# An attention layer on one core: query copies and norm halves on GpSimd and ScalarE, three intermediates kept in PSUM, a new order of the work

## The chip, the core and the metric

The kernel runs on one core of a Trainium2 chip. The metric is device time in microseconds from one launch to its end. A profile of one execution tells what TensorE (PE, with its weight loads as PEld), VectorE (DVE), ScalarE (ACT), GpSimd (POOL), and the DMA queue of SyncE (SP) did in it.

## What is computed

For 8 sequences of 512 rows of 512 numbers the kernel computes `x + ln(attention(ln(x)))`. There are 16 query heads of 64 and one shared key and value head; queries and keys are scaled to length 1; a null key and value is prepended; a bias that a small network draws from the distance of two rows is added, and the mask is causal. Cut to what matters:

```python
xn = ln(x, g_norm)
q = (xn @ Wq).reshape(b, n, HEADS, DIM_HEAD).transpose(0, 2, 1, 3)
k, v = split(xn @ Wkv)                       # one head, null key and value in front
q = l2norm(q) * q_scale
k = l2norm(k) * k_scale
sim = einsum('bhid,bjd->bhij', q, k) * 8.0 + bias      # then the causal mask
attn = softmax(sim)
out = einsum('bhij,bjd->bhid', attn, v)
return x + ln(out.reshape(b, n, 1024) @ Wout, g_out)
```

## The kernel before

**Tiling.** A batch is one sequence: 4 tiles `t` of 128 rows, and 8 pairs `p` of heads. Products that need the precision are made of halves: a number is split in a high half and the rest, and the products hi*hi, hi*lo and lo*hi are summed in PSUM. So each query tile, each block of probabilities, each scaled output has a copy (high half) and a subtraction (low half).

**Runs and steps.** One run per pair: `run(b, p)`, 15 steps in `ORDER`, the same on every engine, each engine executing its own instructions in order. In run `p` the scores of pair `p + 1` are made (8 tiles, `scores` on PE), `add_bias` (DVE) moves each from one of three PSUM banks `ps_s` to `pr` and takes the minimum, the ACT line L1005 makes exponentials and their sums, `high_half` (ACT) and `low_half` (POOL, L1123) write the two halves of a head's probabilities to `hl`, SP transposes them to `pt`, and `weigh_values` (PE) multiplies pair `p - 1` with the values in one of two banks `ps_ob`. `pr` holds one pair, so the bias of the next pair waits for `low_half` of the same head.

**Fills.** Into four places of each run the table `FILL` puts further PE work, each in one of three banks `ps_g` taken in turn (`g_use`, `claim`): `xt` (transposed rows of the next batch), `q0`, `q1` (query projections, 8 tiles a batch), `kv`, `nul`, `kvn`, `nn`, `kt` (keys, values, null scores), `rn` (norms spread over 64 rows), `pnt`, and `c` (output projection, 4 tiles a batch). A bank is free for its next user when `g_drained` was raised for it (`done`). What other engines do for a fill stands in `DVE_STAGES`, `ACT_STAGES`, `POOL_STAGES`: steps counted from that fill. `EVICTS`, `DN_AT` to `LO_AT`, `QB_AT` are steps within a run; a value of 15 or more means the next run.

**Lines that the change touches.**

- Queries: ACT squares a query tile (L963) and copies it from PSUM to `qf` (L965), which frees the bank. DVE sums the squares (L1329) and bounds the sums from below (`qssg`, L1331). POOL raises them to the power -0.5 (`rq`, L1055). DVE multiplies `qf` by `rq` (L1335), ACT rounds it to the high half in `qn` (L956), DVE subtracts (L1342, `low_q`). SP transposes `qn` to `qa`; DVE copies the upper 64 partitions of `qa` to `qb` (L1451) at step `QB_AT`.
- Norms: `denominators` (POOL, L1119) adds the null weight, `invert` (DVE) takes the reciprocal, makes its high half (L1419) and its low half (L1421) in the tail of `hl[0]`, which travel with the next pair's transposition of head 0 (`turn_probs` waits for `parts_made`).
- Outputs: `rn` puts the norms into a bank, ACT copies them to `rb` (L971), DVE multiplies `ps_ob` by `rb` into `rb` (L1407, `scale_out`; this frees `ps_ob`), ACT makes the high half `ot_hi` (L1016), DVE the low half (L1411, `low_out`).
- Result rows: DVE takes mean and variance of a `c` bank, writes centred rows times the gain to `og` (L1356; this frees the bank), POOL makes the reciprocal deviation `crs`, DVE finishes in `res` (L1362), SP stores.

## Time and profile before

| | us |
|---|---|
| median of 3 runs (lowest, highest) | 1268.84 (1257.57, 1269.52) |
| the profiled execution, device time | 1271.63 |
| its span, first to last instruction | 1269.8 |
| busy in it: PE / DVE / ACT / POOL | 952.2 / 955.5 / 717.2 / 602.3 |
| mean granted TensorE clock | 0.843 of 2.4 GHz |

Register, branch, semaphore and DMA-issuing instructions don't count as busy. An idle stretch of an engine is put down to the instruction whose semaphore ended it. PE's ends are modelled, so its busy time is not work at its peak. A DVE instruction that is held while it executes counts as busy.

### The profile page before, as it was taken

The numbers are of one execution on the slowest core, as the hardware profiler recorded it, in microseconds if no ns is written. First come the engines' busy times: TensorE is split into PE (matmuls) and PEld (weight loads), VectorE is DVE, ScalarE is ACT, GpSimd is POOL, SyncE is SP. The second block draws the span as 40 slices with busy tenths as digits, with TensorE's granted clock in tenths as the row PEclk, the third lists the DMA queues.
The fourth block names the chain that finished last, engine by engine and source line by source line (L and its number), as shares of the span: only waits on it lengthen the run. The fifth ranks groups of instructions, "written<-read, shape, count | busy, mean of one in ns | idle before, by whom it ended". The sixth has DMA issues, their size and how long they took to land. (4 is left out here: it accounts for less than half of the span.)

```text
span 1269.8 us, 21995 instructions
## 1 busy us (share of the span) xinstructions
PE 952.2 (75%) x5984; PEld 626.1 (49%) x5984; DVE 955.5 (75%) x2161; ACT 717.2 (56%) x1665; POOL 602.3 (47%) x679
## 2 busy tenths in 40 slices
PE   0647568688777888678777788778787788779668
...
GB/s 170 47 12 130 226 177 135 112 169 151 142 127 156 126 161 137 110 146 163 132 129 136 133 151 148 115 155 149 131 134 134 147 139 151 133 152 168 174 139 59
DMA packets 447290, 174.82 MB, mean 138 GB/s; under 512 B 413144, under 2 KB 413664, under 8 KB 447216
## 3 DMA queue, kind: packets, MB, share of 16 engines
...
## 5 line engine op out<-in xcount | busy, mean ns | idle before, releaser
L1123 POOL TENSOR_TENSOR hl<-pr,hl 128x1280 f16<-128x1280 f32 x128 | 341.5, 2668 | 205.1 <-ACT hl L1035 204.8
L1005 ACT ACTIVATE pr<-pr,mn 128x512 f32<-128x512 f32 (+3 forms) x512 | 284.7, 558 | 266.9 <-DVE mn L1400 264.6
L1400 DVE CUSTOM_DVE_ANT_0 pr<-ps_s,tb,nsn 128x512 f32<-128x512 f32 (+3 forms) x512 | 267.5, 546 | 128.5 <-PE ps_s L779 100.5
L778 PE MATMUL ps_s<-ka,qa 128*128 128x512 f16 (+3 forms) x512 | 178.4, 353 | 218.2 <-DVE mn L1400 178.1
L778 PEld LDWEIGHTS ps_s<-ka,qa 128*128 128x128 f16 x512 | 52.6, 103 | 326.8 <-DVE mn L1400 201.9
L795 PE MATMUL ps_o<-pt,v 128*64 128x256 f16 (+1 forms) x2304 | 173.2, 305 | 4.8 <-issue 4.8
L779 PE MATMUL ps_s<-kb,qb 65*128 65x512 f16 (+3 forms) x512 | 175.5, 353 | 0.0
L1035 ACT ACTIVATE hl<-pr 128x1280 f16<-128x1280 f32 x128 | 161.4, 1261 | 1.4 <-DMA pt<-hl 0.7
L1055 POOL TENSOR_TENSOR rq<-qssg,half 128x8 f32<-128x8 f32 x64 | 105.7, 1652 | 109.1 <-DVE qssg L1331 109.1
L795 PEld LDWEIGHTS ps_o<-pt,v 128*64 128x64 f16 x2304 | 125.1, 131 | 56.2 <-issue 45.0
L716 PE MATMUL ps_g<-wq_hi,xt_hi 128*128 128x512 f32 x256 | 114.0, 446 | 0.0
L826 PE MATMUL ps_g<-wo_hi,ot_hi 128*128 128x512 f32 x256 | 113.3, 443 | 0.8
L826 PE MATMUL ps_g<-wo_lo,ot_hi 128*128 128x512 f32 x256 | 107.0, 418 | 0.0
L826 PE MATMUL ps_g<-wo_hi,ot_lo 128*128 128x512 f32 x256 | 106.7, 417 | 0.0
L716 PE MATMUL ps_g<-wq_lo,xt_hi 128*128 128x512 f32 x256 | 104.4, 408 | 0.0
L716 PE MATMUL ps_g<-wq_hi,xt_lo 128*128 128x512 f32 x256 | 104.1, 407 | 0.0
L1451 DVE COPY qb<-qa 64x1024 f16<-64x1024 f16 x64 | 98.9, 1545 | 0.0
L1005 ACT ACTIVATION_READ_ACCUMULATOR pr<-pr,mn 128x1 f32 x512 | 97.5, 190 | 0.0
L1016 ACT ACTIVATE ot_hi<-rb 128x512 fp32r<-128x512 f32 x64 | 40.2, 629 | 80.8 <-DVE rb L1407 80.8
L1419 DVE TENSOR_SCALAR hl<-rr 128x8 f16<-128x8 f32 x64 | 67.2, 1050 | 12.5 <-DMA pt<-hl 3.7
L1335 DVE TENSOR_TENSOR qf<-qf,rq 128x512 f32<-128x512 f32 x64 | 61.0, 953 | 8.0 <-POOL rq L1055 8.0
L1411 DVE TENSOR_TENSOR ot_lo<-rb,ot_hi 128x512 fp32r<-128x512 f32 x64 | 51.6, 806 | 18.2 <-ACT ot_hi L1016 16.6
...
## 6 DMA issues: line engine op xcount, KB each, us to landing
...
```

Of the source, the lines that this page charges most:

```text
L716: mm = pe.matmul(bank, *pairs[i], start=i == 0, stop=i == 2 * n - 1)
L778: pe.matmul(o, qa[p % 2][:, h, rows], ka[:, 0:S_N[t]], start=True, stop=False)
L779: pe.matmul(o, qb[p % 2][:, h, rows], kb[0:DH + 1, 0:S_N[t]], start=False, stop=True).then_inc(qk_ps, 1)
L795: mm = pe.matmul(bank[h * DH:(h + 1) * DH, q * P:(q + n) * P], v[:, half_v, kb_, :], blocks, start=s == 0 and kb_ == 0 and i == 0, stop=s ...
L826: pe.matmul(bank[:], o[:, q, rows], w[:, q, :], start=q == 0 and w is wo_hi and o is ot_hi, stop=False)
L1005: act.activation(e, e, ACT.Exp, bias=mn[:, s, t:t + 1], scale=-1.0, accum_out=rs[:, s, t:t + 1]).then_inc(exp_done, 1)
L1035: act.activation(hl[h][:, 0:S_ALL], pr[:, h, :], ACT.Copy).then_inc(ph_made, 1)
L1055: pool.tensor_tensor(dst, src, half[:, 0:width], ALU.pow).then_inc(ready, 1)
L1123: pool.tensor_tensor(hl[h][:, S_ALL:2 * S_ALL], pr[:, h, :], hl[h][:, 0:S_ALL], ALU.subtract).then_inc(pl_made, 1)
L1400: dve.tensor_tensor_reduce(pr[:, h, S_AT[t]:S_AT[t] + S_N[t]], ps_s[i % SBANKS][:, 0:S_N[t]], tb[p % 2][:, h, off:off + S_N[t]], 1.0, nsn[ ...
L1419: dve.tensor_scalar(rr_parts[:, 0], rr[:, 2 * p:2 * p + 2, :], RSCALE, None, ALU.mult).then_inc(rhi_made, 1)
L1451: dve.tensor_copy(qb[qp % 2][0:DH], qa[qp % 2][0:DH]).then_inc(qb_ready, 1)
```

## The change

- The copy `qa` to `qb` goes from DVE, step 10, to POOL, step 6 (`copy_high_queries`).
- The lower bound on the squared norms (`qssg`) goes from DVE to POOL, ahead of the power.
- The high half of the reciprocal norms goes from DVE to ACT (`high_norms`, step 7 of the next run), the low half to POOL (`low_norms`). Their scale factor moves into the denominators: one more POOL multiplication by a constant tile `shrink` (`denominators`), undone in `pnt`.
- ACT's copy of the query tile to `qf` is gone; DVE multiplies from the PSUM bank into `qf`. The bank is now freed by that multiplication, not by ACT's copy.
- `scale_out` writes its product back to `ps_ob`; `ot_hi` and `ot_lo` are made from there. `ps_ob` is freed by `low_out`, not by `scale_out`; `rb` is free earlier.
- The centred rows stay in the `c` bank instead of `og`; the last instruction of a result row reads PSUM and frees the bank.
- `FILL`, `EVICTS`, the stage tables and the steps are drawn anew. The stage tables are left out below.

```diff
--- before.py
+++ after.py
...
 FILL = {
-    0: [[('rn', 6, -1)], [], [('rn', 7, -1)], [('c', 0, -1), ('c', 1, -1)]],
-    1: [[('c+', 0, -1)], [('xt', 0, 1)], [('xt', 1, 1), ('c+', 1, -1)], [('c', 2, -1), ('c+', 2, -1)]],
-    2: [[('xt', 2, 1), ('c', 3, -1)], [('c+', 3, -1)], [('xt', 3, 1)], [('rn', 0, 0)]],
-    3: [[('nul', 0, 1), ('nul+', 0, 1), ('rn', 1, 0)], [('q0', 0, 1)], [('q0+', 0, 1), ('rn', 2, 0)], [('kv', 0, 1)]],
-    4: [[('nn', 0, 1)], [('kv+', 0, 1)], [('q0', 1, 1), ('q0+', 1, 1)], [('rn', 3, 0), ('kvn', 0, 1)]],
-    5: [[('q0', 2, 1), ('q0+', 2, 1)], [('q0', 3, 1)], [('q0+', 3, 1)], [('q1', 0, 1), ('q1+', 0, 1)]],
-    6: [[('rn', 4, 0)], [], [], [('q1', 1, 1), ('q1+', 1, 1), ('kt', 0, 1)]],
-    7: [[('rn', 5, 0)], [], [('q1', 2, 1), ('q1+', 2, 1)], [('q1', 3, 1), ('pnt', 0, 0), ('q1+', 3, 1)]],
+    0: [[('rn', 6, -1)], [('pnt', 0, -1)], [('rn', 7, -1)], [('c', 0, -1)]],
+    1: [[('c+', 0, -1)], [('xt', 0, 1), ('c', 1, -1)], [('c+', 1, -1), ('xt', 1, 1)], [('c', 2, -1), ('c', 3, -1)]],
+    2: [[('c+', 2, -1)], [('xt', 2, 1), ('c+', 3, -1)], [('xt', 3, 1)], [('rn', 0, 0)]],
+    3: [[('rn', 1, 0), ('nul', 0, 1), ('q0', 0, 1)], [('nul+', 0, 1)], [('q0+', 0, 1), ('rn', 2, 0)], [('nn', 0, 1)]],
+    4: [[], [('kv', 0, 1), ('kv+', 0, 1)], [('q0', 1, 1), ('q0+', 1, 1)], [('kvn', 0, 1)]],
+    5: [[('q0', 2, 1), ('q0+', 2, 1), ('rn', 3, 0)], [('q0', 3, 1)], [('q0+', 3, 1)], [('q1', 0, 1), ('q1+', 0, 1), ('rn', 4, 0)]],
+    6: [[], [], [], [('kt', 0, 1), ('q1', 1, 1), ('q1+', 1, 1)]],
+    7: [[], [], [('rn', 5, 0), ('q1', 2, 1), ('q1+', 2, 1)], [('q1', 3, 1), ('q1+', 3, 1)]],
...
-ROWS_IN_RUN = {0: (0, 1), 2: (2, 3), 1: ()}
+ROWS_IN_RUN = {0: (1,), 2: (2, 3), 1: (0,)}
...
-STORES_IN_RUN = {1: ((), (0, 1)), 2: ((), (3,)), 3: ((2,), ())}
+STORES_IN_RUN = {1: ((), (0, 1)), 2: ((), (3,)), 3: ((), (2,))}
...
 EVICTS = {
-    0: [(6, -1, 6), (7, -1, 11)],
+    0: [(6, -1, 8), (7, -1, 13)],
...
-    3: [(0, 0, 0), (1, 0, 6)],
-    4: [(2, 0, 3)],
-    5: [(3, 0, 8)],
-    6: [(4, 0, 6)],
-    7: [(5, 0, 11)],
+    3: [(0, 0, 0), (1, 0, 4)],
+    4: [(2, 0, 1)],
+    5: [(3, 0, 7)],
+    6: [(4, 0, 4)],
+    7: [(5, 0, 8)],
...
-DN_AT = [12]
+DN_AT = [9]
...
-RR_AT = [20]
-PNAT_AT = [18]
-HI_AT = [7, 17]
-LO_AT = [5, 15]
+RR_AT = [19]
+PNAT_AT = [24]
+HI_AT = [7, 16]
+LO_AT = [5, 18]
+RH_AT = [22]
+RL_AT = [21]
...
-QB_AT = 10
+QB_AT = 6
...
+        shrink = sb("shrink", [P, 2 * T])
...
-        og = sb("og", [P, D])
-        ksq, kh = og[:, 0:T * DH].rearrange("p (t d) -> p t d", t=T), og[:, T * DH:].rearrange("p (t d) -> p t d", t=T)
+        ksq, kh = sb("ksq", [P, T, DH])[:], sb("kh", [P, T, DH])[:]
...
             def store(b, t):
...
-                sp.wait_ge(res_made, at(b, T, t + 1))
+                drained(sp, b, "c", t)
...
         def _(pe):
...
                 if s == 0:
...
-                    wait(pe, on_made, at(b, PAIRS, p - OBANKS + 1))
+                    wait(pe, o_drained, at(b, PAIRS, p - OBANKS + 1))
...
                 elif name in ("q0", "q1") and s == 1:
...
-                    act.wait_ge(qf_ready, at(b, 2 * T, T * c + i + 1))
+                    drained(act, b, name, i)
...
-                    wait(act, qn_ready, n - 1)
-                    act.activation(qf[:, i % 2], rows, ACT.Copy).then_inc(done, 1)
                 elif name == "rn":
...
-                    wait(act, o_drained, at(b, PAIRS, i))
+                    wait(act, on_made, at(b, PAIRS, i))
...
                 elif name == "pnt":
...
-                    act.activation(pnt[0:H, :], bank[0:H, :], ACT.Copy)
-                    act.activation(pnt[Q:Q + H, :], bank[0:H, :], ACT.Copy).then_inc(pnh_made, 1)
+                    act.activation(pnt[0:H, :], bank[0:H, :], ACT.Copy, scale=1.0 / RSCALE)
+                    act.activation(pnt[Q:Q + H, :], bank[0:H, :], ACT.Copy, scale=1.0 / RSCALE).then_inc(pnh_made, 1)
...
             def run(b, p):
...
-                            act.activation(ot_hi[:, i, :], rb[:], ACT.Copy).then_inc(oh_made, 1)
+                            act.activation(ot_hi[:, i, :], ps_ob[i % OBANKS][:], ACT.Copy).then_inc(oh_made, 1)
...
+                    for d in due(RH_AT, b, p, step):
+                        high_norms(*d)
                     for d in due(PN_AT, b, p, step):
...
+            def high_norms(b, p):
+                act.wait_ge(rr_ready, at(b, PAIRS, p + 1))
+                turned(act, b, p, 0)
+                act.activation(rr_parts[:, 0], rr[:, 2 * p:2 * p + 2, :], ACT.Copy).then_inc(rhi_made, 1)
             def high_half(b, p, h):
...
         def _(pool):
...
+            pool.memset(shrink[:], 1.0 / RSCALE).then_inc(consts, 1)
...
             def root(dst, src, width, ready):
...
                     if s == 0:
+                        pool.wait_ge(qss_made, n + 1)
+                        pool.sem_inc(pool_passed, 1)
+                        pool.tensor_scalar(qssg[:, i % 2, :], qss[:, i % 2, :], 1e-24, None, ALU.max).then_inc(qssg_made, 1)
...
             def denominators(b, p):
...
-                pool.tensor_tensor(den[:, s:s + 2, :], rs[:, s:s + 2, :], pn[:, s:s + 2, :], ALU.add).then_inc(den_ready, 1)
+                pool.tensor_tensor(den[:, s:s + 2, :], rs[:, s:s + 2, :], pn[:, s:s + 2, :], ALU.add).then_inc(sum_ready, 1)
+                pool.wait_ge(sum_ready, at(b, PAIRS, p + 1))
+                pool.tensor_tensor(den[:, s:s + 2, :], den[:, s:s + 2, :], shrink[:].rearrange("p (h t) -> p h t", h=2), ALU.mult
+                                   ).then_inc(den_ready, 1)
+            def low_norms(b, p):
+                pool.wait_ge(rhi_made, at(b, PAIRS, p + 1))
+                pool.tensor_tensor(rr_parts[:, 1], rr[:, 2 * p:2 * p + 2, :], rr_parts[:, 0], ALU.subtract).then_inc(parts_made, 1)
+            def copy_high_queries(b, p):
+                qa_turned(pool, b, p)
+                pool.sem_inc(pool_passed, 1)
+                wait(pool, biased, at(b, 64, 8 * (p - 1)))
+                pool.sem_inc(pool_passed, 1)
+                pool.tensor_copy(qb[p % 2][0:DH], qa[p % 2][0:DH]).then_inc(qb_ready, 1)
...
             def low_half(b, p, h):
...
                     for d in due(LO_AT, b, p, step):
...
+                    if step == QB_AT and pair(b, p + 2)[0] is not None:
+                        copy_high_queries(*pair(b, p + 2))
+                    for d in due(RL_AT, b, p, step):
+                        low_norms(*d)
                     for d in due(PNAT_AT, b, p, step):
...
             def null_key():
...
-                    dve.wait_ge(qss_made, n + 1)
-                    dve.tensor_scalar(qssg[:, i % 2, :], qss[:, i % 2, :], 1e-24, None, ALU.max).then_inc(qssg_made, 1)
...
-                drained(dve, b, f"q{c}", i)
+                wait(dve, qn_ready, n - 1)
...
-                dve.tensor_tensor(qf[:, i % 2], qf[:, i % 2],
-                                  rq[:, i % 2, :].unsqueeze(2).broadcast_to([P, HC, DH]), ALU.mult).then_inc(qf_ready, 1)
+                dve.tensor_tensor(qf[:, i % 2], bank[:, :].rearrange("p (h d) -> p h d", h=HC),
+                                  rq[:, i % 2, :].unsqueeze(2).broadcast_to([P, HC, DH]), ALU.mult).then_inc(done, 1)
...
             def low_q(b, c, i):
...
-                    wait(dve, res_made, at(b, T, t))
-                    if t == 0:
-                        dve.wait_ge(kn_ready, min(b + 2, B) if isinstance(b, int) else b + 2)
-                    dve.scalar_tensor_tensor(og[:], bank[:], cmv[:, t % 2, 0:1], gout_row[:], ALU.subtract, ALU.mult
-                                             ).then_inc(done, 1)
+                    dve.scalar_tensor_tensor(bank[:], bank[:], cmv[:, t % 2, 0:1], gout_row[:], ALU.subtract, ALU.mult
+                                             ).then_inc(og_made, 1)
...
-                drained(dve, b, "c", t)
+                dve.wait_ge(og_made, at(b, T, t + 1))
...
-                dve.scalar_tensor_tensor(res[t % 2][:], og[:], crs[:, t % 2, :], res[t % 2][:], ALU.mult, ALU.add).then_inc(res_made, 1)
+                dve.scalar_tensor_tensor(res[t % 2][:], bank[:], crs[:, t % 2, :], res[t % 2][:], ALU.mult, ALU.add).then_inc(done, 1)
...
             def fill_stage(name, i, b, s):
...
                 elif name == "pnt":
...
-                    dve.tensor_tensor(pnt[2 * Q:2 * Q + H, :], bank[0:H, :], pnt[0:H, :].bitcast(F32), ALU.subtract).then_inc(done, 1)
+                    dve.scalar_tensor_tensor(pnt[2 * Q:2 * Q + H, :], bank[0:H, :], 1.0 / RSCALE, pnt[0:H, :].bitcast(F32), ALU.mult, ALU.subtract
+                                             ).then_inc(done, 1)
                 elif name == "c":
...
             def scale_out(b, p):
...
-                dve.tensor_tensor(rb[:], ps_ob[p % OBANKS][:], rb[:], ALU.mult).then_inc(on_made, 1)
+                dve.tensor_tensor(ps_ob[p % OBANKS][:], ps_ob[p % OBANKS][:], rb[:], ALU.mult).then_inc(on_made, 1)
...
             def low_out(b, p):
...
-                dve.tensor_tensor(ot_lo[:, p, :], rb[:], ot_hi[:, p, :].bitcast(F32), ALU.subtract).then_inc(o_drained, 1)
+                dve.tensor_tensor(ot_lo[:, p, :], ps_ob[p % OBANKS][:], ot_hi[:, p, :].bitcast(F32), ALU.subtract).then_inc(o_drained, 1)
...
             def invert(b, p):
...
-                turned(dve, b, p, 0)
-                wait_apart(rr_ready, at(b, PAIRS, p + 1))
-                dve.tensor_scalar(rr_parts[:, 0], rr[:, 2 * p:2 * p + 2, :], RSCALE, None, ALU.mult).then_inc(rhi_made, 1)
-                wait_apart(rhi_made, at(b, PAIRS, p + 1))
-                dve.scalar_tensor_tensor(rr_parts[:, 1], rr[:, 2 * p:2 * p + 2, :], RSCALE, rr_parts[:, 0], ALU.mult, ALU.subtract
-                                         ).then_inc(parts_made, 1)
...
             def run(b, p):
...
-                    if step == QB_AT and pair(b, p + 2)[0] is not None:
-
-                        qb_, qp = pair(b, p + 2)
-                        qa_turned(dve, qb_, qp)
-                        dve.tensor_copy(qb[qp % 2][0:DH], qa[qp % 2][0:DH]).then_inc(qb_ready, 1)
...
```

## Rows read from the trace of the kernel before

**Rows 1.** The page's first part: busy time, share of the span, instructions of each engine.
```profile
PE 952.2 (75%) x5984; PEld 626.1 (49%) x5984; DVE 955.5 (75%) x2161; ACT 717.2 (56%) x1665; POOL 602.3 (47%) x679
```

**Rows 2.** Busy time by stretch (columns as in the header): batches 2 to 7, single runs, the last batch.
```profile
core 0: us, PE busy (x) PEld busy (x) DVE busy (x) ACT busy (x) POOL busy (x), PEclk, DMA share, GB/s
251.50:1114.40 862.90, 683.15 (x4423) 455.00 (x4424) 682.08 (x1560) 511.11 (x1213) 432.27 (x486) 0.86 0.59 141
...
695.90:716.40 20.50, 15.56 (x93) 9.72 (x94) 15.58 (x31) 12.61 (x30) 9.20 (x11) 0.75 0.55 145
...
1114.40:1216.20 101.80, 78.45 (x549) 49.50 (x550) 79.46 (x185) 63.13 (x155) 50.76 (x53) 0.80 0.72 166
```

**Rows 3.** Waits from 251.5 to 1114.4 us: who, for whom: us, times, longest.
```profile
PE ps_s L778 <- DVE mn L1400: 126.8, 75, 4.6
...
PE ps_s L778 <- ACT kb L1025: 33.9, 7, 4.9
...
PE ps_g L708 <- DVE xs L1259: 16.4, 12, 1.8
```

**Rows 4.** Groups by line, whole span: busy us, mean ns | idle before; DVE lines that move away.
```profile
L1451 DVE COPY qb<-qa 64x1024 f16<-64x1024 f16 x64 | 98.9, 1545 | 0.0
L1419 DVE TENSOR_SCALAR hl<-rr 128x8 f16<-128x8 f32 x64 | 67.2, 1050 | 12.5 <-DMA pt<-hl 3.7
L1421 DVE SCALAR_TENSOR_TENSOR hl<-rr,hl 128x8 f16<-128x8 f32 x64 | 36.2, 566 | 9.9 <-DVE hl L1419 8.6
L1331 DVE TENSOR_SCALAR qssg<-qss 128x8 f32<-128x8 f32 x64 | 24.3, 380 | 2.2
```

**Rows 5.** Timeline at 687 us: start, us, engine, line.
```profile
687.45 2.65 POOL L1123 TENSOR_TENSOR hl<-pr,hl 128x1280 f16<-128x1280 f32 x1 [0.99 <-ACT hl L1035]
...
687.52 2.60 DVE L1419 TENSOR_SCALAR hl<-rr 128x8 f16<-128x8 f32 x1
```

**Rows 6.** Single lines: duration in ns, shortest/median/longest, first and last start.
```profile
L1451 DVE COPY qb<-qa x64: 410/1816/2326, 121.5 to 1215.2; 64x1024 f16<-64x1024 f16 x64
...
L1419 DVE TENSOR_SCALAR hl<-rr x64: 171/187/2612, 148.8 to 1231.4; 128x8 f16<-128x8 f32 x64
```

**Rows 7.** Groups by line: DVE lines that change their operands' place, and their nearest of kin.
```profile
L1335 DVE TENSOR_TENSOR qf<-qf,rq 128x512 f32<-128x512 f32 x64 | 61.0, 953 | 8.0 <-POOL rq L1055 8.0
...
L1411 DVE TENSOR_TENSOR ot_lo<-rb,ot_hi 128x512 fp32r<-128x512 f32 x64 | 51.6, 806 | 18.2 <-ACT ot_hi L1016 16.6
...
L1407 DVE TENSOR_TENSOR rb<-ps_o,rb 128x512 f32<-128x512 f32 x64 | 44.0, 687 | 4.3 <-PE ps_o L795 2.8 <-ACT rb L971 0.9
...
L1362 DVE SCALAR_TENSOR_TENSOR res<-og,crs,res 128x512 f32<-128x512 f32 x32 | 37.2, 1164 | 12.9 <-POOL crs L1055 7.3 <-DMA res<-x 4.0 <-issue 1.3
...
L1356 DVE SCALAR_TENSOR_TENSOR og<-ps_g,cmv,gout_row 128x512 f32<-128x512 f32 x32 | 24.0, 751 | 1.1
```

**Rows 8.** Groups by line: POOL's and ACT's nearest rows to what they gain or lose.
```profile
L1123 POOL TENSOR_TENSOR hl<-pr,hl 128x1280 f16<-128x1280 f32 x128 | 341.5, 2668 | 205.1 <-ACT hl L1035 204.8
...
L965 ACT ACTIVATE qf<-ps_g 128x512 f32<-128x512 f32 x64 | 37.7, 589 | 0.2 <-DVE qn L1342 0.2
...
L1119 POOL TENSOR_TENSOR den<-rs,pn 128x8 f32<-128x8 f32 x64 | 18.6, 291 | 45.6 <-ACT pn L1030 45.6
...
L1030 ACT ACTIVATE pn<-dn 128x8 f32<-128x8 f32 x64 | 13.1, 204 | 13.1 <-POOL dn L1113 12.8
```

**Rows 9.** Waits over the whole span: on a transposition, and on a freed `c` bank.
```profile
PE ps_g L708 <- DVE og L1356: 6.2, 6, 1.2
...
ACT hl L1035 <- DMA pt<-hl: 0.7, 1, 0.7
```

**Rows 10.** Timeline at 682 us: one query tile's copy and its product.
```profile
682.02 0.59 ACT L965 ACTIVATE qf<-ps_g 128x512 f32<-128x512 f32 x1
...
686.58 0.69 DVE L1335 TENSOR_TENSOR qf<-qf,rq 128x512 f32<-128x512 f32 x1 [0.43 <-POOL rq L1055]
```

**Rows 11.** Groups by line: a DVE line left as it is, with two inputs in SBUF.
```profile
L1342 DVE TENSOR_TENSOR qn<-qf,qn 128x512 f16<-128x512 f32 x64 | 43.9, 686 | 1.4 <-ACT qn L956 1.4
```

More of the change, by code:

```diff
@@ L93 @@
     'kv+': [-3],
-    'kvn': [2, 6],
+    'kvn': [-1, 4],
     'nn': [3],
@@ L97 @@
     'xt': [-7, -3, 5],
-    'c+': [3, 5],
-    'q0+': [2, 7, 10],
+    'c+': [2, 6],
+    'q0+': [3, 7, 9],
     'q1+': [2, 6, 8],
-    ('c+', 1): [-1, 5],
-    ('xt', 1): [-7, -5, 3],
-    ('q0+', 0): [2, 7, 11],
+    ('c+', 1): [0, 4],
+    ('xt', 1): [-8, -3, 5],
+    ('q0+', 0): [2, 7, 13],
     ('q0+', 1): [3, 7, 8],
-    ('c+', 3): [2, 4],
+    ('c+', 3): [2, 3],
+    ('q1+', 0): [1, 6, 8],
+    ('xt', 0): [-7, -2, 4],
+    ('q0+', 2): [4, 9, 14],
+    ('q1+', 1): [1, 3, 9],
+    ('q1+', 3): [2, 3, 8],
+    ('c+', 2): [2, 5],
 }
 ACT_STAGES = {
-    'kv+': [-1],
-    'nul+': [-1],
-    'kvn': [-2],
-    'pnt': [-1],
-    'xt': [3],
-    'q0+': [0, 7],
-    'q1+': [1, 5],
-    'rn': [0],
-    ('xt', 2): [3],
-    ('q0+', 2): [-2, 6],
-    ('xt', 3): [2],
-    ('q1+', 2): [1, 7],
-    ('xt', 0): [-4],
-    ('rn', 0): [-2],
-    ('rn', 5): [0],
-    ('q1+', 1): [1, 8],
+    'kv+': [3],
+    'nul+': [0],
+    'kvn': [0],
+    'pnt': [-4],
+    'xt': [2],
+    'q0+': [-1, 7],
+    'q1+': [-1, 7],
+    'rn': [-1],
+    ('xt', 2): [2],
+    ('q0+', 2): [-2, 10],
+    ('xt', 3): [0],
+    ('q1+', 2): [0, 5],
+    ('xt', 0): [2],
+    ('rn', 0): [0],
+    ('rn', 5): [-3],
+    ('q1+', 1): [1, 6],
     ('q0+', 0): [0, 8],
+    ('rn', 6): [-1],
+    ('q1+', 3): [-1, 7],
 }
 POOL_STAGES = {
-    'kvn': [2],
+    'kvn': [-4],
     'xt': [-11],
-    'c+': [-1],
-    'q0+': [-2, 6],
-    'q1+': [1, 4],
-    ('q0+', 0): [3, 8],
-    ('q1+', 0): [1, 21],
-    ('q1+', 1): [1, 8],
-    ('q0+', 2): [0, 7],
+    'c+': [-2],
+    'q0+': [-1, 6],
+    'q1+': [-1, 4],
+    ('q0+', 0): [0, 11],
+    ('q1+', 0): [3, 20],
+    ('q1+', 1): [2, 14],
+    ('q0+', 2): [2, 11],
     ('c+', 1): [0],
     ('xt', 1): [-9],
-    ('q0+', 1): [-2, 8],
-    ('c+', 2): [0],
+    ('q0+', 1): [0, 7],
+    ('c+', 2): [-2],
 }
-DN_AT = [12]
+DN_AT = [9]
 PN_AT = [14]
 DEN_AT = [14]
-RR_AT = [20]
-PNAT_AT = [18]
-HI_AT = [7, 17]
-LO_AT = [5, 15]
+RR_AT = [19]
[4 more added lines that the diff above has]
+RL_AT = [21]
 KT_AT = 14
-QB_AT = 10
+QB_AT = 6
 OL_LAG = 1
@@ L421, in build @@
         qk_ps = sem("qk_ps"); biased = sem("biased"); exp_done = sem("exp_done")
-        dn_ready = sem("dn_ready"); pn_ready = sem("pn_ready"); den_ready = sem("den_ready"); rr_ready = sem("rr_ready"); rhi_made = sem("rhi_made"); parts_made = sem("parts_made"); pick_made = sem("pick_made"); rn_read = sem("rn_read")
+        dn_ready = sem("dn_ready"); pn_ready = sem("pn_ready"); den_ready = sem("den_ready"); rr_ready = sem("rr_ready"); sum_ready = sem("sum_ready"); rhi_made = sem("rhi_made"); parts_made = sem("parts_made"); pick_made = sem("pick_made"); rn_read = sem("rn_read")
         ph_made = sem("ph_made"); pl_made = sem("pl_made"); pnat_ready = sem("pnat_ready")
@@ L661, in _ @@
         def _(pe):
-            pe.wait_ge(consts, 4)
+            pe.wait_ge(consts, 5)
             pe.wait_ge(id_made, 2)
@@ L945, in fill_stage @@
                     wait(act, kss_made, at(b, 1, 0))
-                    wait(act, res_made, at(b, T, -T))
                     act.activation(ksq, bank[:, :].rearrange("p (t n) -> p t n", t=T)[:, :, 0:DH],
@@ L1050, in _ @@
                                pattern=[[-1, P]], channel_multiplier=1).then_inc(id_made, 1)
[L1051 removed]
+            pool.wait_ge(consts, 5)
             def root(dst, src, width, ready):
@@ L1164, in _ @@
             dve.wait_ge(net_in, 16 * 3)
-            dve.wait_ge(consts, 4)
+            dve.wait_ge(consts, 5)
             dve.tensor_scalar(row_g0, row_g0, -1.0, None, ALU.mult).then_inc(gains, 1)
@@ L1280, in keys @@
                     return
-                wait(dve, res_made, at(b, T, -T))
                 dve.wait_ge(rk_ready, at(b, 1, 1))
```

3 lines of the change are left out of this document (1 added, 2 removed).

## The prediction, made before the changed kernel ran

> **What bounds the kernel now.** Start with the page's busy times: PE and DVE are busy for equal shares, 952.2 and 955.5 of 1269.8 us, ACT and POOL well behind [rows 1]. No engine is full, so the next question is who waits for whom where the work repeats. Batches 2 to 7 take 862.9 us, 48 runs of 17.98 us; in a mean run PE is busy for 14.23 us, DVE for 14.21 us, ACT for 10.6, POOL for 9.0 [rows 2]. PE's idle 3.74 us of a run are almost all explained by three waits: 126.8 us for score banks that `add_bias` on DVE has not yet emptied, 33.9 us for the mask row of ACT at the start of a batch, 16.4 us for normalised rows of DVE [rows 3]. Divided by 48 that is 2.64, 0.71 and 0.34 us. So DVE, in its strict order, holds PE up by 2.98 us in a run, and PE is not far from being the bound itself.
>
> Then ask what DVE does in its 14.2 us. The copy `qa` to `qb` takes 1545 ns in the mean, the high half of 8 numbers per row 1050 ns [rows 4]. The same instructions also run in 410 and 171 ns, with medians of 1816 and 187 [rows 6]. The timeline tells why: `low_half` on POOL starts at 687.45 and lasts 2.65 us; the high half on DVE starts 0.07 us later, lasts 2.60 us and ends with it [rows 5]. DVE was not working, it was held. The excess over the shortest run is 98.9 - 64 x 0.410 = 72.7 us for the one and 67.2 - 64 x 0.171 = 56.3 us for the other. The Trainium skill ("SBUF — State Buffer", section "Who interferes with whom") says that POOL and DVE share a pair of SBUF ports as an exclusive lock, whoever is first, that copies, `tensor_scalar` and operations with two inputs in SBUF need it, and that one with a single SBUF input outside the two-port modes doesn't; by that rule the trace agrees.
>
> **The change, part by part.**
>
> DVE loses four lines: 98.9 + 67.2 + 36.2 + 24.3 = 226.6 us [rows 4]. Three more lines read a PSUM bank where they read two SBUF tiles: the query product, the low output half, the result row. They now take 953, 806 and 1164 ns; their nearest kin, one input in PSUM and one in SBUF, takes 687 ns, and the kin of the result row 751 [rows 7]. That gives 61.0 + 51.6 + 37.2 - (64 + 64) x 0.687 - 32 x 0.751 = 37.8 us. The bounds are 0 (the hold-ups come from where they stand, and stay) and these 37.8; I take the latter, since L1407 and L1356 already have the new operands. Writing to PSUM instead of SBUF (`scale_out`, centred rows) is not in the trace for such a DVE operation; between 0 and, if it cost as much as a second pass of the tile, 96 x 0.7 = 67 us, I take 0, near the equal times of the lines with one operand there. DVE: -264, or 4.13 us in each of 64 runs; its 14.21 become 10.1.
>
> ACT loses 64 copies of 589 ns, 37.7 us, and gains 64 conversions like L1030, 64 x 0.204 = 13.1 us [rows 8]: -24.6, off the path that I follow. It also gets a wait: `high_norms` waits for DVE's reciprocal, and behind it on ACT stand the exponentials of head 1. DVE makes the reciprocal at its step 4 and ACT waits at step 7, after the exponentials of head 0, for which DVE must have passed step 4 already; so I cost it at nothing, and at most 0.2 us a run, the reciprocal behind the last bias of head 0: 13 us.
>
> POOL gains the copy and three small operations a run (lower bound, multiplication in the denominators, low norm half). The small ones are like L1119: 3 x 64 x 0.291 = 56 us [rows 8]. A copy on POOL doesn't occur. From above, the two-input `low_half` does 1280 elements in 2.67 us, so 1024 in 2.13 us; from below, half of that for one input, 1.07 us. I take 1.3, nearer to the lower end: 83 us, with bounds 68 and 136. POOL goes from 602 to about 741 us (bounds 726 and 794), 11.2 us a run. 
>
> What stands behind these on POOL? `low_norms` waits for ACT, with the null scores and denominators queued behind it; those need the last bias of the run, later still. In `QB_AT` order the copy comes right after `low_half` of head 0 and ahead of `low_norms`, and the transposition of head 0 on SP's queue waits for `parts_made`. So that transposition leaves some 1.3 + 0.3 us later, and with it SP's next bias load. Nothing waits for it today: the only wait for a transposition on ACT is 0.7 us in all [rows 9], and PE reads the result more than a run later. If this cover were gone, the cost would be 64 x 1.6 = 102 us.
>
> PSUM banks are held longer. A query bank was free at 682.61, when ACT's copy ended; the product ends at 687.27 [rows 10], 4.66 us later. A `c` bank is held for one more DVE instruction and POOL's `crs`, about 1.5 us; `ps_ob` for ACT's and DVE's halves, about 2 us. With three banks `g` and 30 uses a batch a bank comes round every 144 / 10 = 14.4 us, and PE's present waits for a `c` bank are 6.2 us in all [rows 9]. The new `FILL` parts the two `c` tiles of run 0, and `EVICTS` puts the two ends of pair 0 and the product into its bank four steps apart. I take 0 to 24 us (32 `c` tiles, half of them 1.5 us late) and put in 0.
>
> **The sum.** DVE has 4.13 us less to do in a run, but PE can give back at most the 2.98 us that DVE makes it wait. DVE would then stand at 10.1 of about 16 us, 63% instead of 79%; PE at 14.2 of 16, 89%. Hand-overs between the two don't vanish at such a load, so I leave a third, 1.0 us a run, and count 2.0 us: 64 x 2.0 = 128 us. A run of 16.0 us is above the last batch, which has no projections of queries and takes 101.8 / 7 = 14.5 us [rows 2]; so this floor isn't reached. The profiled execution took 1271.6 us, its span 1269.8, the median of the runs is 1268.8: 1271.6 - 128 = 1143.6, and 2.8 less to compare with medians: 1141. I say 1140.
>
> **The rivals.**
>
> PE gives back all 2.98 us, and works faster. The granted clock has a mean of 0.86 in batches 2 to 7, and 0.75 in run 0 [rows 2], where PE waits most, so part of the time at 1.2 GHz may go with the waits. 64 x 2.98 = 191 gives 1078; if the clock rose to 0.93, 14.23 x (1 - 0.86 / 0.93) x 64 = 69 more, 1009. Half of that: 1044. Against it: POOL and ACT hand-overs stay. 1040 to 1095, chance 0.22.
>
> POOL takes the gain back. POOL's share of a 16 us run goes from 50 to 70%, and DVE keeps operations that POOL can hold, `low_q` with two inputs in SBUF, 64 x 686 ns, unhindered today [rows 11]. If each met POOL half-way through a `low_half`, 1.33 us, that were 85 us, and as much again if the new copy or a power stood ahead of the product of the same tile: 170 of the 264 us return, and 94 x 2.0 / 4.13 = 46 us remain: about 1223. For it speaks that the present order leaves `low_q` alone only by its place, and that every place is new. The Trainium skill ("Perfetto Trace Analysis", section "Optimizing Scalar/DVE Operations") warns that offloading between these two engines might not help since they share a port; the trace agrees on the sharing. 1190 to 1255, chance 0.16.
>
> Nothing comes of it. DVE's relief turns into DVE idling, since PE waits for something in the same place: `low_half` before the next bias, or the mask row's 33.9 us [rows 3]. Against it: the DVE waits are the longest of PE's. 1256 to 1282, chance 0.06.
>
> Slower, by the banks. If PE waited out the 4.66 us at a query bank in 32 of 64 tiles, that were 149 us, and the whole 128 are gone from 28 tiles on. With all 64 tiles the time were 1141 + 298 = 1439, with 40 of them 1327. Against it: the product must be over 14 us late by the order before its bank is wanted. Chance 0.05.
>
> **How the numbers follow.** The forecast, 1095 to 1190 us around 1140, has a chance of 0.51, the others 0.22, 0.16, 0.06 and 0.05. A range for 8 in 10 takes most of the two neighbours: 1060 to 1225. Measurements of this kernel tell about 1% from no change; faster by more than that: 0.51 + 0.22 + 0.16 less a little for the bounds of the POOL case, 0.88; within 1%: 0.07; slower: 0.05.
>
> **What the profile after would show.** Right, if L1419, L1421, L1331 and L1451 are gone from DVE and its busy time is near 690 us; if the DVE product, low half and result row take about 690, 690 and 750 ns; if POOL is near 740 us; if PE's waits for `add_bias` fall by more than half. The clock step is right if the mean granted clock passes 0.86 over all. Wrong, if PE's long waits name freed `ps_g` banks (the slower case), if `low_q` swells from 0.69 us to over 1.5 (the POOL case), or if DVE idles while PE still waits for the same lines.

## The result, and the profile after

The changed kernel takes 1208.2 us in the median (1205.3 to 1211.1 in 4 runs), the kernel before on the same chip 1263.2 (1256.8 to 1269.5): a ratio of 0.957, 95% interval 0.949 to 0.964. It is faster by 55 us, where 128 were forecast. The time lies within the range of the prediction, but outside the forecast's own bounds (1095 to 1190) and inside those of the rival in which POOL takes the gain back (1190 to 1255). The direction held, the size didn't.

Busy times over the whole span (page of the kernel after, part 1), to be held against [rows 1]:

```profile
PE 936.0 (78%) x5984; PEld 616.6 (51%) x5984; DVE 740.1 (61%) x1905; ACT 693.3 (58%) x1665; POOL 692.5 (58%) x936
```

DVE lost 215 us of work. The stretch that answers to batches 2 to 7 in [rows 2], and run 0 of one batch (windows; after the stretch its length, then busy time and instructions by engine, granted clock, DMA share, GB/s):

```profile
233.30:1051.00 817.70, 674.91 (x4423) 451.34 (x4424) 523.25 (x1368) 493.71 (x1213) 501.73 (x680) 0.87 0.72 149
654.80:673.70 18.90, 13.10 (x87) 7.60 (x86) 10.39 (x26) 11.55 (x27) 11.44 (x17) 0.64 0.73 151
```

The 48 runs take 817.7 us instead of 862.9: 45 of the 66 us between the two spans (the profiled execution before lies at the upper end of its runs, 1271.6 us, the one after at the lower, 1205.5). Take PE's busy time from the length: PE is idle for 142.8 us there, before for 179.8. So PE got back 37.0 us of waiting and 8.2 us of busy time, the clock being 0.87 instead of 0.86. What PE waited for in this stretch (who, for whom: us, times, longest), to be read beside [rows 3]:

```profile
PE ps_s L788 <- DVE mn L1431: 62.5, 69, 5.6
PE ps_g L718 <- DVE xs L1295: 21.3, 12, 3.4
PE ps_s L788 <- ACT kb L1034: 17.2, 7, 2.5
PE ps_g L836 <- DVE xt_lo L1300: 9.1, 6, 1.5
PE ps_g L718 <- DVE res L1392: 8.2, 6, 1.4
PE ps_g L726 <- DVE qf L1368: 8.0, 11, 1.1
PE ps_g L745 <- ACT xs L947: 7.2, 6, 1.2
PE ps_s L788 <- POOL qb L1151: 4.5, 6, 0.8
PE ps_g L814 <- DVE qf L1368: 3.6, 6, 1.8
PE ps_g L814 <- DVE res L1392: 3.4, 6, 0.6
```

The long wait of before, for biases, is halved (126.8 to 62.5). The mask row's is halved too. But the list is longer. The wait for normalised rows grew (16.4 to 21.3), and so did the waits for `ps_g` banks that another line has yet to free: the rows that name `xt_lo`, `res` and `qf` add up to 32.3 us, where the old kernel waited 6.2 us in the same stretch, for `og`. The DVE and POOL lines that changed (groups by line: busy us, mean ns | idle before):

```profile
L1375 DVE TENSOR_TENSOR qn<-qf,qn 128x512 f16<-128x512 f32 x64 | 60.2, 950 | 26.0 <-ACT qn L965 25.9
L1295 DVE TENSOR_SCALAR xs<-xs,mv,rstd 128x512 f32<-128x512 f32 x32 | 47.1, 1471 | 0.9 <-POOL rstd L1070 0.9
L1442 DVE TENSOR_TENSOR ot_lo<-ps_o,ot_hi 128x512 fp32r<-128x512 f32 x64 | 44.2, 691 | 43.8 <-ACT ot_hi L1023 43.8
L1368 DVE TENSOR_TENSOR qf<-ps_g,rq 128x512 f32<-128x512 f32 x64 | 44.0, 687 | 30.0 <-POOL rq L1070 29.5
L1392 DVE SCALAR_TENSOR_TENSOR res<-ps_g,crs,res 128x512 f32<-128x512 f32 x32 | 23.8, 745 | 3.9 <-DMA res<-x 3.1 <-POOL crs L1070 0.7
L1151 POOL COPY qb<-qa 64x1024 f16<-64x1024 f16 x64 | 65.9, 1030 | 2.6 <-DMA qa<-qn 2.4 <-DVE mn L1431 0.2
```

### The profile page after: what moved, and what is told of

Same layout as the page of the kernel before. It is cut to its first block, busy times and chain, and to the rows that moved or that the text cites. A ratio compares the mean times of both kernels' runs of the same rounds, so it can differ in the third digit from the quotient of the medians.

```text
span 1203.7 us, 22061 instructions
## 1 busy us (share of the span) xinstructions
PE 936.0 (78%) x5984; PEld 616.6 (51%) x5984; DVE 740.1 (61%) x1905; ACT 693.3 (58%) x1665; POOL 692.5 (58%) x936
## 4 chain that ended last, share of the span: by engine, by line
PE 40%; issue 20%; DVE 17%; POOL 11%; ACT 7%; DMA 2%; DVEq 1%; POOLq 0%; SPq 0%; ACTq 0%
PE ps_g L726 14%; PE ps_g L836 11%; POOL hl L1155 5%; PE ps_o L805 4%; DVE pr L1431 4%; PE ps_s L788 4%; POOL rq L1070 4%; ACT pr L1012 4%; PE ps_s L789 3%; DVE qf L1368 1%; PE ps_g L718 1%; DVE cbn L1382 1%; POOL qb L1151 1%; DVE mn L1431 1%; PE ps_g L814 1%
## 5 line engine op out<-in xcount | busy, mean ns | idle before, releaser
L788 PE MATMUL ps_s<-ka,qa 128*128 128x512 f16 (+3 forms) x512 | 168.8, 338 | 121.7 <-DVE mn L1431 79.0
L805 PE MATMUL ps_o<-pt,v 128*64 128x256 f16 (+1 forms) x2304 | 164.5, 291 | 10.7 <-DMA pt<-hl 5.2
L789 PE MATMUL ps_s<-kb,qb 65*128 65x512 f16 (+3 forms) x512 | 168.6, 337 | 0.0
L805 PEld LDWEIGHTS ps_o<-pt,v 128*64 128x64 f16 x2304 | 117.4, 124 | 63.6 <-issue 53.9
L1070 POOL TENSOR_TENSOR rq<-qssg,half 128x8 f32<-128x8 f32 x64 | 114.8, 1793 | 5.3
L726 PEld LDWEIGHTS ps_g<-wq_hi,xt_hi 128*128 128x128 f32 x256 | 55.2, 216 | 46.4 <-DVE qf L1368 28.0
L1375 DVE TENSOR_TENSOR qn<-qf,qn 128x512 f16<-128x512 f32 x64 | 60.2, 950 | 26.0 <-ACT qn L965 25.9
L1442 DVE TENSOR_TENSOR ot_lo<-ps_o,ot_hi 128x512 fp32r<-128x512 f32 x64 | 44.2, 691 | 43.8 <-ACT ot_hi L1023 43.8
L1151 POOL COPY qb<-qa 64x1024 f16<-64x1024 f16 x64 | 65.9, 1030 | 2.6 <-DMA qa<-qn 2.4
L836 PEld LDWEIGHTS ps_g<-wo_hi,ot_hi 128*128 128x128 f32 x256 | 52.4, 205 | 23.2 <-DVE xt_lo L1300 10.8
```

The costliest lines, as they stand in the source:

```text
L726: mm = pe.matmul(bank, *pairs[i], start=i == 0, stop=i == 2 * n - 1)
L788: pe.matmul(o, qa[p % 2][:, h, rows], ka[:, 0:S_N[t]], start=True, stop=False)
L789: pe.matmul(o, qb[p % 2][:, h, rows], kb[0:DH + 1, 0:S_N[t]], start=False, stop=True).then_inc(qk_ps, 1)
L805: mm = pe.matmul(bank[h * DH:(h + 1) * DH, q * P:(q + n) * P], v[:, half_v, kb_, :], blocks, start=s == 0 and kb_ == 0 and i == 0, stop=s ...
L836: pe.matmul(bank[:], o[:, q, rows], w[:, q, :], start=q == 0 and w is wo_hi and o is ot_hi, stop=False)
L1070: pool.tensor_tensor(dst, src, half[:, 0:width], ALU.pow).then_inc(ready, 1)
```

## The experiments

A time is the median of its runs, with the lowest and highest; the ratio is to the kernel before on the same chip (medians 1263 to 1265 us), with its 95% interval. "The stretch" is always the 48 runs of six batches that correspond to the first window above.

### What stands between the kernel after and its forecast: the loop

Five times, 136 us apart, the timeline of the kernel after shows all of DVE, ACT and PE at rest. One of them:

```profile
655.71 0.69 DVE L1368 TENSOR_TENSOR qf<-ps_g,rq 128x512 f32<-128x512 f32 x1 [0.17 <-POOL rq L1070]
661.27 0.75 DVE L1431 CUSTOM_DVE_ANT_0 pr<-ps_s,tb,nsn 128x512 f32<-128x512 f32 x1 [4.87 <-issue]
...
662.08 0.29 PE L788 MATMUL ps_s<-ka,qa 128*128 128x128 f16 x1 [5.32 <-DVE mn L1431]
```

DVE has nothing to wait for here ("issue"): PE's score for this bias ended at 655.4 us. Between the two DVE lines lies the jump back to the top of the loop over batches 1 to 6, five jumps in all; the gaps are 4.80 to 5.10 us long. In the kernel before they are 2.50 to 2.83 us long, and PE's wait behind one is put down to DVE's bias like any other (timeline of the kernel before):

```profile
700.50 0.75 DVE L1400 CUSTOM_DVE_ANT_0 pr<-ps_s,tb,nsn 128x512 f32<-128x512 f32 x1 [2.83 <-issue]
...
701.32 0.29 PE L778 MATMUL ps_s<-ka,qa 128*128 128x128 f16 x1 [3.03 <-DVE mn L1400]
```

Two kernels without the jump:

```diff
-    with eng.Fori(1, B - 1) as b:
+    for b in range(1, B - 1):
         batch(b)
```

The kernel after, written out:

> The kernel after, with batches 1 to 6 written out one behind the other instead of as a loop; the same instructions in the same order on every engine. Theory of the loop's back edge: the gaps before run 0 (4.9 us on DVE, 2.9 us on ACT) come from the jump back; without a jump they shrink to under 1 us, PE's idle time in run 0 falls from 5.7 us to 1 or 2 us as in other runs, and six edges give 6 x 4 = 24 us: about 1184 us. Rival, the order tables: run 0 waits because of the order drawn for it, so PE's 5 us there stay and the time is 1203 to 1210 us.

Measured: 1182.4 us (1181.5 to 1187.3), ratio 0.936 (0.932 to 0.939). The same place in its timeline:

```profile
645.52 0.69 DVE L1368 TENSOR_TENSOR qf<-ps_g,rq 128x512 f32<-128x512 f32 x1 [0.17 <-POOL rq L1070]
646.13 0.74 DVE L1431 CUSTOM_DVE_ANT_0 pr<-ps_s,tb,nsn 128x512 f32<-128x512 f32 x1
```

Its run 0 (windows), and PE's waits for biases in the stretch (waits):

```profile
644.60:658.00 13.40, 10.69 (x87) 6.35 (x87) 9.75 (x26) 11.22 (x26) 11.30 (x17) 0.87 1.11 211
```

```profile
PE ps_s L788 <- DVE mn L1431: 37.7, 62, 1.8
```

The gap in this place is gone, run 0 takes 13.4 us instead of 18.9, and PE runs at a mean clock of 0.87 there instead of 0.64. So 26 us of the kernel after are the jump and what it draws after it. (DVE isn't free of such gaps: in the stretch of the written-out kernel eleven of 1.0 to 2.1 us end on "issue" before a bias, one of them at the stretch's start as in the loop. What they cost PE isn't shown.) The kernel before, written out:

> The kernel before, with batches 1 to 6 written out in the same way. Theory of the loop's back edge: before, only DVE has a gap there (3.1 us), partly under the mask row's wait, so 6 x 1 to 2 us: about 1252 us, and the pair of written-out kernels is about 12 us further apart than the pair of loops. Rival (the edge costs both the same, or nothing): the distance between the two kernels stays at 55 us.

Measured: 1243.4 us (1240.8 to 1245.4), ratio 0.983 (0.979 to 0.987), 21 us, more than expected. Whether the change made the jump dearer stays open: DVE's gaps did grow, but the two written-out kernels are 61 us apart and the two loops 55, half-way between the two expectations, and 5 us is within what the intervals allow. The jump was there before and hid in waits that I had booked as DVE's load: written out, PE in the kernel before waits 114.3 us for biases instead of 126.8.

### The place of a line, not its length

The other wait that grew is for the normalised rows (L1295), which POOL holds: 1471 ns in the mean where the shortest run takes 496. The timeline of the kernel after shows how PE comes to wait for it in run 1:

```profile
676.07 0.18 DVE L1292 BATCH_NORM_AGGREGATE mv<-bn 128x2 f32<-128x6 f32 x1
...
679.59 0.35 DVE L1431 CUSTOM_DVE_ANT_0 pr<-ps_s,tb,nsn 128x128 f32<-128x128 f32 x1
...
680.92 0.76 DVE L1386 SCALAR_TENSOR_TENSOR ps_g<-ps_g,cmv,gout_row 128x512 f32<-128x512 f32 x1
681.59 0.54 DVE L1295 TENSOR_SCALAR xs<-xs,mv,rstd 128x512 f32<-128x512 f32 x1
...
682.15 2.75 DVE L1295 TENSOR_SCALAR xs<-xs,mv,rstd 128x512 f32<-128x512 f32 x1
682.18 1.11 PE L718 MATMUL ps_g<-ident,xs 128*128 128x128 f32 x4 [3.10 <-DVE xs L1295]
```

The statistics of the tile are ready at 676.25, POOL's `rstd` from them at 677.15. The scaling that PE wants runs unheld, in 0.54 us; it only stands behind biases and an output tile in DVE's order. The held one, 2.75 us, is the second tile's, and nobody waits for it. First the hold itself was taken away in three ways. The scaling to ACT (shown in part):

```diff
-  dve.tensor_scalar(xs[:, t % 2, :], xs[:, t % 2, :], mv[:, t, 0:1], rstd[:, t:t + 1], ALU.subtract, ALU.mult)
+  act.activation(xs[:, i % 2, :], xs[:, i % 2, :], ACT.Identity, bias=nmr[:, i:i + 1], scale=rstd[:, i:i + 1])
...
```

> The kernel after with the scaling of the normalised rows (47.1 us on DVE, held up by POOL in many of its 32 runs) moved to ACT as one activation with scale and bias a tile, and two small operations more a tile on POOL for the bias. Theory of the moved holds: PE's 3.55 us a batch behind this line go, 8 x 3.5 = 28 us, DVE 690 us busy: about 1180 us. Rival, that another wait stands right behind it (ACT's exponentials come later by 0.6 us a tile, score banks then wait): 1200 to 1215 us.

Measured: 1206.0 us (1190.0 to 1210.3), ratio 0.954 (0.951 to 0.957): no gain over the kernel after. The profiled execution is the fastest, 1190 us, and even in it PE waits longer for these rows, now on ACT (waits in the stretch):

```profile
PE ps_g L721 <- ACT xs L944: 32.1, 12, 4.1
```

So this run doesn't tell what the hold costs: the scaling lost its hold and got a worse place. POOL's low half cut into four instructions (shown without its semaphore):

```diff
-  pool.tensor_tensor(hl[h][:, S_ALL:2 * S_ALL], pr[:, h, :], hl[h][:, 0:S_ALL], ALU.subtract)
+  n = S_ALL // 4
+  for k in range(4):
+      pool.tensor_tensor(hl[h][:, S_ALL + k * n:S_ALL + (k + 1) * n], pr[:, h, k * n:(k + 1) * n], hl[h][:, k * n:(k + 1) * n], ALU.subtract)
```

> The kernel after with the low half of the probabilities on POOL cut into four instructions of 320 columns; the same work. If POOL gives the port back between them, DVE's scaling of the rows is held for at most 0.7 us and falls from 1.47 to under 1.0 us: 1190 us. Rival: DVE gets no turn, or POOL's four starts cost more than the shorter holds save: the mean of the scaling stays over 1.3 us and the time is 1205 to 1225 us.

Measured: 1209.3 us (1208.6 to 1210.2), ratio 0.957 (0.953 to 0.962). Of the theory the first half holds, DVE is no longer held for long; of the rival the time. Its groups by line, and PE's waits in the stretch:

```profile
L1157 POOL TENSOR_TENSOR hl<-pr,hl 128x320 f16<-128x320 f32 x512 | 403.5, 822 | 127.3 <-ACT hl L1049 127.1
L1298 DVE TENSOR_SCALAR xs<-xs,mv,rstd 128x512 f32<-128x512 f32 x32 | 23.3, 729 | 0.9 <-POOL rstd L1070 0.9
```

```profile
PE ps_s L788 <- POOL qb L1151: 41.8, 25, 2.9
PE ps_g L718 <- DVE xs L1298: 19.3, 12, 2.8
```

The scaling halves, to 729 ns, yet PE waits for it almost as long. The time itself is no test of the hold, since the cut has a price of its own: POOL's 64 us more come out at the copy `qb`, for which PE now waits 41.8 us instead of 4.5. The Trainium skill ("SBUF — State Buffer", section "Who interferes with whom") says that the first engine keeps the shared ports for its whole instruction; the trace agrees: with POOL instructions of 0.82 us the longest scaling fell from 2.95 to 1.13 us, since DVE gets its turn between two of them.

The low half made for a quarter of the columns:

```diff
-  pool.tensor_tensor(hl[h][:, S_ALL:2 * S_ALL], pr[:, h, :], hl[h][:, 0:S_ALL], ALU.subtract)
+  n = S_ALL // 4
+  pool.tensor_tensor(hl[h][:, S_ALL:S_ALL + n], pr[:, h, 0:n], hl[h][:, 0:n], ALU.subtract)
```

> The kernel after, but the low half of the probabilities on POOL is made for a quarter of its columns only (the rest stays zero, so the output has less precision); everything else, the transfers too, is the same. POOL loses about 128 x 2 = 256 us and no longer holds DVE for 2.65 us at a time. Theory of the holds: the scaling of the rows falls from 1.47 to about 0.6 us, the low query half from 0.95 to 0.69, DVE to about 680 us, and PE's waits behind them (3.55 and 1.52 us a batch, part of the bias waits) go: 1165 to 1185 us. Rival, that PE's remaining waits sit in the order and in the loop's back edge and not in the holds: 1195 us or more.

Measured: 1155.9 us (1154.7 to 1160.4), ratio 0.916 (0.911 to 0.921), 52 us less than the kernel after. But not by the theory. The stretch (windows) and PE's waits in it:

```profile
229.60:1006.50 776.90, 651.81 (x4422) 437.41 (x4422) 487.32 (x1368) 492.80 (x1213) 320.88 (x678) 0.90 0.74 157
```

```profile
PE ps_s L788 <- DVE mn L1434: 61.7, 75, 4.9
PE ps_g L718 <- DVE xs L1298: 21.9, 12, 3.4
```

The scaling is free of POOL (728 ns), and the waits for it and for the biases are what they were. PE's idle time fell by 17.7 us (776.9 - 651.8 = 125.1), mostly at output banks, at `qb` and at the mask row, and its busy time by 23.1, at a clock of 0.90. The low half is finished 1.8 us earlier here, so what comes behind it gains; which of its followers (transposition, bias of the next pair, or the rest of POOL's queue) PE feels was not parted, nor whether these 52 us and the gains below would add up.

Then the place alone, one number of the table:

```diff
-    ('xt', 0): [-7, -2, 4],
+    ('xt', 0): [-7, -5, 4],
```

> The kernel after with one number of its order table changed: the scaling of the first tile of rows stands on DVE three steps earlier, ahead of two score biases and the statistics and scaling of an output tile. Theory of the place: PE's 3.1 us a batch in run 1 come from the three biases and the output tile that DVE does first, and fall under 1 us, 8 x 2.5 = 20 us, with some of PE's time at the lower clock: about 1183 us. Rival, that the scaling is late because POOL holds it (1.47 us in the mean against 0.54): the wait stays, 1203 to 1210 us.

Measured: 1184.2 us (1181.1 to 1186.2), ratio 0.937 (0.931 to 0.943): 24 us, as the theory of the place says. The line (groups by line), then PE's next use of the rows in run 1 (timeline), the stretch (windows) and the wait in it (waits):

```profile
L1295 DVE TENSOR_SCALAR xs<-xs,mv,rstd 128x512 f32<-128x512 f32 x32 | 48.4, 1512 | 0.9 <-POOL rstd L1070 0.9
```

```profile
666.53 0.66 PE L718 MATMUL ps_g<-ident,xs 128*128 128x128 f32 x4 [1.06 <-DVE xs L1295]
```

```profile
235.40:1027.60 792.20, 661.21 (x4422) 442.67 (x4422) 523.14 (x1368) 494.47 (x1213) 502.91 (x680) 0.89 0.73 154
```

```profile
PE ps_g L718 <- DVE xs L1295: 8.7, 12, 1.1
```

The line is as long as ever, 1512 ns, and PE's wait for it falls from 21.3 to 8.7 us. In the stretch PE has 11.8 us less idle time, and 13.7 us less busy time: the same matmuls, at 0.89 instead of 0.87.

Both places mended:

> Both at once: the batches written out instead of a loop, and the scaling of the first tile three steps earlier. If the two waits are independent, 1182 - 20 = 1162 us. Rival, that the time saved at one place is waited out at the next one (the output banks in run 2): 1172 to 1182 us.

Measured: 1157.8 us (1157.5 to 1165.8), ratio 0.918 (0.911 to 0.925). The gains add up (26 + 24 = 50 us), and this kernel beats both. Its stretch (windows), and PE's waits for DVE's biases and rows in it (waits):

```profile
237.10:1003.50 766.40, 656.27 (x4422) 442.32 (x4422) 516.97 (x1368) 493.90 (x1212) 503.68 (x679) 0.90 0.77 159
```

```profile
PE ps_s L788 <- DVE mn L1431: 34.4, 60, 1.8
...
PE ps_g L718 <- DVE xs L1295: 8.1, 12, 1.1
```

### What the moves are worth, and what the tables did

The kernel after in the order tables of before (`FILL`, `EVICTS`, stage tables, steps; `RH_AT` and `RL_AT` at 22):

> The moves between engines and the PSUM operands of the kernel after, with the order tables of the kernel before (norm halves one and two steps behind the reciprocal as in the kernel after). Theory that the tables were needed: held banks and POOL's queue collide with the old places and the gain is a half or less, 1235 us or more. Rival, that the new tables cost what is missing (run 1 has five halves of output projections and grew by 3.2 us): the moves alone give more than 55 us, 1190 us or less.

Measured: 1351.1 us (1348.1 to 1351.7), ratio 1.067 (1.064 to 1.071). In the old order the moves make the kernel slower by 86 us. Where, tell the stretch (windows) and PE's waits in it:

```profile
250.70:1193.20 942.50, 721.38 (x4422) 483.84 (x4422) 512.54 (x1368) 490.94 (x1213) 506.63 (x678) 0.81 0.62 129
```

```profile
PE ps_s L780 <- POOL qb L1143: 100.1, 30, 5.4
PE ps_g L828 <- DVE res L1384: 29.7, 6, 5.0
PE ps_s L780 <- DVE mn L1423: 20.1, 17, 4.1
```

The waits for biases fall from 126.8 to 20.1 us, further than forecast; how much of that is relief, and how much is DVE catching up while PE stands elsewhere, isn't parted. In their place PE waits for the copy `qb` on POOL and for banks. With the copy put back on DVE, in DVE's old place:

> The moves and PSUM operands of the change in the order tables of before, but with the copy of the query halves left on DVE, where it stood. In the run with the copy on POOL, PE waited 16.7 us a batch for this copy, 6.0 for query banks and 7.2 for output banks. Theory that the copy's place behind POOL's low half is what made the moves slower than before: 8 x 16.7 = 134 us go, about 1217 us. Rival, that the held banks alone eat the gain: the waits for banks grow as the copy's go, and the time stays over 1265 us.

Measured: 1310.9 us (1309.7 to 1311.6), ratio 1.038 (1.032 to 1.043). The copy's 100 us are gone, but only 40 of them come out: the bias waits are back at 73.7 us and the waits for output banks grew (waits in the stretch).

```profile
PE ps_s L780 <- DVE mn L1421: 73.7, 56, 4.4
PE ps_g L828 <- DVE res L1382: 31.6, 6, 5.3
...
PE ps_g L710 <- DVE res L1382: 21.4, 6, 3.6
```

So also the output banks' hold was undone (shown in part; the last instruction of the row reads `og` again, too):

```diff
-  dve.scalar_tensor_tensor(bank[:], bank[:], cmv[:, t % 2, 0:1], gout_row[:], ALU.subtract, ALU.mult).then_inc(og_made, 1)
+  dve.scalar_tensor_tensor(og[:], bank[:], cmv[:, t % 2, 0:1], gout_row[:], ALU.subtract, ALU.mult).then_inc(done, 1)
```

> The moves in the old order, with the copy of the query halves on DVE as in the run of 1311 us, and with the centred output rows in SBUF again, so that an output bank is free one instruction earlier. PE waited 8.83 us a batch for output banks there and 1.03 in the kernel before. Theory of the held banks: 8 x 7.8 = 62 us go, about 1249 us. Rival, that the longer rows on DVE (1164 ns against 747, 32 of them) bring the bias waits back or that the query banks take over: 1275 us or more.

Measured: 1252.7 us (1247.7 to 1256.0), ratio 0.991 (0.989 to 0.994): 58 us, as expected. And the query banks' hold (`act.activation(qf[:, i % 2], rows, ACT.Copy).then_inc(done, 1)` back on ACT):

> As the run before, and the query tiles are copied out of PSUM by ACT again, so that query banks are free early too. What is left of the change in the old order are the moves of the small operations (norm halves, lower bound, denominators' factor) and the scaled outputs in PSUM; DVE has about 90 us less to do than before. Theory of the held banks: PE's 6.35 us a batch for query banks go as well, 1249 - 51 = about 1198 us, faster than before. Rival, that 90 us less on DVE are worth nothing to PE: 1240 to 1265 us.

Measured: 1243.2 us (1242.2 to 1244.3), ratio 0.983 (0.977 to 0.990). Only 10 us, where 51 were expected. The waits for query banks are gone, but those for biases are back, from 76.3 to 109.1 us (waits in the stretch):

```profile
PE ps_s L781 <- DVE mn L1429: 109.1, 66, 4.5
```

The two stand in the same places: in run 4 of a batch 1.6 us for a bank and 1.4 for biases became 3.1 for biases. A bank held longer and a DVE with more to do stop PE there alike. 88 us less on DVE (955.5 to 868.0 over the span) are worth 21 us there.

In the new order the copy alone was put back on DVE, at its new step:

> The kernel after with the copy of the query halves back on DVE, at the step at which POOL makes it; nothing else changes. DVE gets up to 99 us, POOL loses 66. Theory that PE gives back a fixed share of what DVE loses (55 of 200 us in the change, a quarter): 1208 + 25 = about 1233 us. Rival, that each PE wait has its own place and this copy stands before none of them: 1200 to 1215 us. Second rival, that the copy is what PE waited for: 1208 + 64 x 0.7 = 1250 us.

Measured: 1217.7 us (1215.4 to 1231.4), ratio 0.967 (0.960 to 0.975): some 10 us more than the kernel after by the medians, with intervals that overlap. The second rival is out. The run doesn't part the other two: DVE's busy time rose by only 37.5 us (740.1 to 777.6), since `low_q` is no longer held (683 ns instead of 950), and a quarter of 37.5 is these 10 us.

Neither the new tables with the old code nor the new order without the query banks' hold was run, so what each is worth by itself isn't shown.

## Why the prediction was right and wrong

**What bounds the kernel.** Right in direction. DVE held PE up, and its relief gave the gain. But of 2.98 us a run not all was DVE's load: the kernel before loses 21 us to the jump of its loop, and 12.5 us of the bias waits went with it. The view that would have told it was at hand: a gap of 2.83 us that ends on "issue".

**DVE's terms.** The three lines with PSUM operands came out as put in: 687, 691 and 745 ns against 687, 687 and 751, and writing to PSUM cost next to nothing (`scale_out` 692 ns against 687, the centred rows 759 against 751). DVE is busy for 740 us, not 690. 40 of these 50 us are holds at lines that hardly had any before: POOL now meets the scaling of the rows (23.5 to 47.1 us) and `low_q` (43.9 to 60.2). The sum had put this at nothing; it is the mechanism of the rival in which POOL takes the gain back, and the time lies in that rival's range. But that this mechanism cost the time isn't shown. `low_q` swelled to 0.95 us, not over 1.5, and what its hold costs was not measured by itself; with the scaling's hold nearly gone (low half in four, or for a quarter of the columns) PE waits 19.3 and 21.9 us for the rows, 21.3 with it. POOL does matter to PE in another way, as the 52 us of the shorter low half show.

**POOL and ACT.** ACT lost 23.9 us (24.6 said). POOL is at 692.5, not 741: the copy takes 1.03 us, just under the lower bound, the small operations 0.20 to 0.25 us, not 0.29, and POOL's other lines together 18 us less than before. The Trainium skill ("GPSIMD Engine Reference", section 3.1) states a cost from which I had estimated 0.88 us for the copy; 1.03 is nearer to that than my 1.3.

**The clock.** It rose by little, to 0.856 over all (0.843 in the profile before; 0.86 and 0.87 in the stretch). In run 0 it fell, to 0.64, behind the 5.3 us in which PE stood at the jump; without that wait the same run has 0.87. With the earlier scaling busy time went along with the wait: in the stretch, 11.8 us of idle and 13.7 of busy time.

**The step that failed** is in the sum: "Hand-overs between the two don't vanish at such a load, so I leave a third, 1.0 us a run, and count 2.0 us". A run of 16.0 us with 14.23 of busy time leaves PE idle for 1.77 us, 85 us in the stretch. It was 142.8, 2.97 us a run. The waits that were to shrink to a third, for biases and rows, were 143.2 us in the stretch (126.8 + 16.4) and became 83.8 (62.5 + 21.3): 1.75 us a run stayed, not 1.0. The third was a guess from a load, and load alone doesn't set these waits. Two places, the jump (26 us) and the scaling of one tile behind an output tile (24 us), explain 50 of the 68 us between 1140 and 1208; with both mended the two waits come to 42.5 us (34.4 + 8.1), 0.89 us a run. Time did fall by a quarter of what DVE lost here (55 of 215 us) and with the small moves alone (21 of 88), but that is no rule: 24 us came at an unchanged load of DVE, and in the old order the same relief cost 86.

A second term was too small. Banks, put in at 0 with bounds up to 24, cost PE 32.3 us of waiting in the stretch instead of 6.2; 23.2 of them are behind `qf` and `res`, which now hold a bank longer, the rest behind `xt_lo`, a line that the change only gave a new place. A gain that I hadn't counted made up for part of it: the mask row's wait fell by 16.7 us. So it is partly luck that the kernel with both places mended takes 766 us for the stretch, the 16.0 us a run of the forecast: PE is idle for 110 us in it instead of 85, and busy for 656 instead of 683.

**Held banks and the copy's place** were put at nothing on the strength of the new tables. In the old tables they are worth 58 and 10 us (output and query banks) and 40 (copy), and turn a gain into a loss of 86. I had weighed the copy's delay for the transposition behind it, and not for PE, whose scores wait for `qb` itself (4.5 us in the stretch of the kernel after, 100.1 in the old order). So the rival "slower, by the banks" came true for the moves in the old order, though by output banks and the copy more than by the query banks that it named; with the new tables it didn't.
